# A root among the scatters, scatters across a stage's border, and shared chunks behind the tiles, in a net of eight layers

## The chip, the cores and the metric

The kernel runs on one core of a Trainium2 chip. It is one program with five engines: TensorE (PE) multiplies, VectorE (DVE) and ScalarE (ACT) work on tiles, GpSimd (POOL) does small work and issues software DMAs, SyncE (SP) issues the other DMAs. The metric is the device time of one execution in microseconds. Three runs of the kernel before took 2357.43, 2359.43 and 2361.61 us, median 2359.43.

## The reference

Eight layers follow one another on x of 8 x 512 tokens with 128 features. After each, x becomes layernorm(x + layer(x)):

```
x = LN(x + softmax attention with a sliding window(x))        # layer 0
x = LN(x + experts, capacity rule(x))
x = LN(x + gated recurrence(x))                                # layer 1
x = LN(x + ternary FFN(x))
x = LN(x + softmax attention with a chunk mask(x))             # layer 2
x = LN(x + sum_e w_e(x) * (relu(x W1_e + b1_e) W2_e + b2_e))   # layer 2, sparse FFN
x = LN(x + linear attention(x))                                # layer 3
x = LN(x + sum_e w_e(x) * (gelu(x W1_e + b1_e) W2_e + b2_e)    # layer 3, sparse FFN
         + gelu(x Ws1 + bs1) Ws2 + bs2)                        # and its shared expert
```

In both sparse FFNs a token has eight experts to choose from, w_e is a softmax over its two best logits and zero for the others. The hidden size is 512. The shared expert takes every token.

## The kernel before

x lies in eight chunks of 512 tokens (NC = 8), each of four blocks of 128 (NB = 4). Each layer is a block of its own with one instruction list for each engine; a block ends with a barrier of all engines (a DRAIN on each, and then the wait of line 74). The Norm of a chunk is shared: VectorE makes mean and variance (`ve`, line 342), POOL the root `rstd` = ve^-0.5 (`pool_root`, line 348), and VectorE scales with it (`x_new`, line 360).

**Sending tokens to experts.** The attention ahead of a sparse FFN also decides each token's two experts, chunk by chunk (the class Gate). VectorE reckons for each token two places in a DRAM table `slot_x` that is sorted by expert (`slot`, line 256). On POOL `pool_stage` (line 259) waits until all scatters of the chunk before have landed, and copies the chunk's rows into `xrow`; `pool_send` (line 268) waits for the places and issues eight indirect software DMAs, the scatters, from `xrow` to `slot_x` (line 275), each 128 rows. Each adds 16 to `sent` when it has landed. Chunk 7's stage and send are not in the attention's block but are the first thing on POOL in the FFN's block (line 2741). POOL's instructions run in the order in which they are written: in layer 2 the eight scatters of chunk 6 stand ahead of chunk 7's root, in layer 3 behind it.

**The sparse FFN** (function `sparse_ffn`, its block from line 2684). The 8192 rows in `slot_x` are worked off in 23 tiles (TILES) of 512 rows, each of one expert. Layer 3's shared expert adds eight jobs (JD = 8) that work on chunks of x directly and stand ahead of the tiles; layer 2 has none. At the block's start VectorE plans which rows and which expert each tile has (`plan`). SP loads the shared weights into the fourth of four weight buffers `ew` (line 2688), waits for the plan, loads three experts' weights (line 2703), waits for `sent` of all 64 scatters, and then loads the tiles' rows `xs` (line 2694) and the further weights as buffers come free.

A job is four steps. Each step has three products of 512 columns up and three down on TensorE (a split in high and low parts), `h` and `h_hi` on ScalarE (lines 2841, 2842) and `h_lo` on VectorE (line 3006). The next tile's rows are turned in (`TX`, line 2763) and the output of the job before last is turned out (`TY`, line 2792) between the steps. In the third step VectorE takes that output (`take_y`): a chunk's is added to `x_tok`, a tile's is copied to `ytok` (line 2958), from where POOL sends it home with four scatters to `token_y` (line 2747).

**The end of the sparse FFN.** When all tiles' scatters have landed, SP loads for each chunk the two rows of each token (`yc`, line 2731). ScalarE multiplies the second one by its weight (`weigh_second`, line 2856), VectorE merges (`combine`, from line 2972: `part`, `res`, statistics, `minus`, `ve`), POOL makes the root and `shift` (lines 2753, 2755), ScalarE scales (line 2867) and SP stores. `yc` has two buffers.

## Time and profile before

| what | value |
| --- | --- |
| median of three runs | 2359.43 us |
| profiled execution | 2352.58 us, its span 2350.9 us |
| mean granted clock of TensorE | 0.895 |
| busy share: PE, DVE, ACT, POOL | 79%, 68%, 53%, 40% |
| layer 2's attention ends, its FFN starts | 1558 us |
| layer 3's attention ends, its FFN starts | 2081 us |
| last tile's work done, merging of chunks | 2290 us to 2341 us |

A timeline has one line for a run of equal instructions: start and length in us, engine, source line, operation, output<-inputs with their sizes, and how often. In brackets stand the idle time of the engine before it and what ended that. "<-issue" means that nothing the profile shows was waited for. A name with q behind the engine (POOLq, SPq) is the engine's sequencer or queue; a line of SPq is the issue of a DMA, and its length that of a group of issues with the waits among them. DVE is VectorE, ACT ScalarE, POOL GpSimd, PE TensorE. The granted clock is a share of full speed: 1.00 is 2.4 GHz, 0.50 is 1.2 GHz. In the FFN "L_ffn_ew" is a weight buffer, "L_ffn_H" and "L_ffn_Y" are the sums of the products up and down.

### The profile page before, as it was taken

To read this page: it belongs to the slowest core of one execution; us is meant where nothing else is said; L and a number is where in the kernel's file an instruction comes from. 1 tells how busy PE (TensorE), PEld (TensorE's weight loads), DVE (VectorE), ACT (ScalarE), POOL (GpSimd) and SP (SyncE) were. 2 spreads that over 40 slices of the span, in tenths; PEclk is the share of its full clock that TensorE was granted. 3 is DMA by queue.
4 is the path that set the end of the run, shared out by engine and by line. 5 is a ranking of instruction groups with operands and counts; after the bars stand their busy time and mean duration, and the time that the engine had idled before them with its cause. 6 is when DMAs were issued, how large, how long until landed. Compare 5 with 4: busy or idle time off the path is not lost. (4 is left out here: it accounts for less than half of the span.)

```text
span 2350.9 us, 39089 instructions
## 1 busy us (share of the span) xinstructions
PE 1851.6 (79%) x11188; PEld 1364.8 (58%) x11188; DVE 1591.1 (68%) x4705; ACT 1250.7 (53%) x2205; POOL 933.0 (40%) x1279
## 2 busy tenths in 40 slices
PE   4888888488556999979999999929954877659990
PEld 3666666355335777646666666518843765547770
DVE  4888888488775556467777777637755766546774
ACT  3666666266334545446656666508854222148883
POOL 3776767198214444310011111135651033331673
PEclk6999999699667999979999999959975999879995
DMA  4111111142004455410011101035732000033653
GB/s 137 28 28 31 27 27 28 37 163 113 35 27 123 148 181 183 153 28 19 24 28 31 31 27 31 24 107 201 244 106 70 5 27 27 27 108 115 215 189 111
DMA packets 94096, 191.92 MB, mean 82 GB/s; under 512 B 15372, under 2 KB 54223, under 8 KB 86816
## 3 DMA queue, kind: packets, MB, share of 16 engines
q1 hardware_dynamic: 75712, 142.38, 18.9%
q0 software_dynamic: 18272, 48.21, 6.3%
q8 instruction: 51, 0.84, 0.1%
q14 instruction: 61, 0.50, 0.1%
HBM read 105.04 MB, written 57.72 MB: 69 GB/s over the span
## 5 line engine op out<-in xcount | busy, mean ns | idle before, releaser
L1071 ACT ACTIVATE L_attn_probs<-L_attn_SE 128x384 f32<-128x384 f32 (+1 forms) x640 | 331.2, 538 | 298.6 <-PE L_attn_SE L877 176.5
L348 POOL TENSOR_TENSOR rstd<-ve,m_half 128x4 f32<-128x4 f32 x48 | 51.9, 1081 | 668.6 <-DVE ve L342 668.3
L850 PE MATMUL L_attn_SM<-L_attn_k_head,L_attn_q_st 128*128 128x256 f32 (+2 forms) x1024 | 279.8, 347 | 38.7 <-DVE L_attn_mx L1184 16.7
L859 PE MATMUL L_attn_SE<-L_attn_qm_st,L_attn_k_head 128*128 128x256 f32 (+2 forms) x1024 | 281.2, 344 | 11.7 <-DVE L_attn_qm_st L1206 7.9
L2747 POOL DMA_INDIRECT token_y<-L_ffn_ytok,L_ffn_home x184 | 197.9, 1076 | 187.9 <-DVE L_ffn_ytok L2958 140.2
L1181 DVE TENSOR_REDUCE L_attn_mx<-L_attn_SM 128x1 f32<-128x512 f32 (+3 forms) x512 | 229.1, 484 | 63.6 <-PE L_attn_SM L869 60.6
L850 PEld LDWEIGHTS L_attn_SM<-L_attn_k_head,L_attn_q_st 128*128 128x128 f32 x1024 | 174.0, 194 | 112.6 <-DVE L_attn_mx L1184 43.3
L1184 DVE CUSTOM_DVE_ANT_0 L_attn_SM<-L_attn_SM,L_attn_max_mask 128x256 f32<-128x256 f32 (+1 forms) x512 | 187.3, 418 | 55.7 <-PE L_attn_SM L850 53.7
L3006 DVE TENSOR_TENSOR L_ffn_h_lo<-L_ffn_h,L_ffn_h_hi 128x512 fp32r<-128x512 f32 x216 | 150.8, 698 | 76.4 <-ACT L_ffn_h_hi L2842 72.6
L859 PEld LDWEIGHTS L_attn_SE<-L_attn_qm_st,L_attn_k_head 128*128 128x128 f32 x1024 | 166.5, 193 | 54.1 <-ACT L_attn_probs L1071 25.4
L2841 ACT ACTIVATE L_ffn_h<-L_ffn_H,L_ffn_ew 128x512 f32<-128x512 f32 x216 | 149.7, 693 | 83.9 <-PE L_ffn_H L485 76.8
L915 PE MATMUL L_attn_OT<-L_attn_probs,L_attn_vals 128*32 128x256 f32 (+3 forms) x2048 | 153.2, 406 | 6.8 <-POOL L_attn_probs L771 5.1
L2842 ACT ACTIVATE L_ffn_h_hi<-L_ffn_H,L_ffn_ew 128x512 fp32r<-128x512 f32 x216 | 148.9, 690 | 0.0
L770 POOL TENSOR_SCALAR_AFFINE_SELECT L_attn_probs<-L_attn_probs 128x256 f32<-128x256 f32 x256 | 105.0, 410 | 107.5 <-ACT L_attn_probs L1071 105.8
L275 POOL DMA_INDIRECT slot_x<-L_ffn_g_xrow,L_ffn_g_slot x128 | 125.5, 980 | 47.4 <-issue 30.5
L1666 DVE TENSOR_TENSOR ter_h_lo<-ter_hid,ter_h_hi 128x512 fp32r<-128x512 f32 x96 | 76.4, 799 | 91.8 <-ACT ter_h_hi L1611 91.6
L2318 POOL TENSOR_TENSOR L_ffn_acc<-L_ffn_acc,L_ffn_yw 128x512 f32<-128x512 f32 x64 | 104.1, 1658 | 38.3 <-DVE L_ffn_yw L2554 38.3
L483 PE MATMUL ter_B<-ter_h_hi,ter_w_hi 128*128 128x512 f32 x256 | 104.0, 406 | 3.3 <-DVE ter_h_lo L1666 2.4
L485 PE MATMUL ter_B<-ter_h_hi,ter_w_lo 128*128 128x512 f32 x256 | 101.5, 396 | 0.0
L484 PE MATMUL ter_B<-ter_h_lo,ter_w_hi 128*128 128x512 f32 x256 | 101.3, 396 | 0.0
L1611 ACT ACTIVATE ter_h_hi<-ter_hid 128x512 fp32r<-128x512 f32 x96 | 60.7, 632 | 67.1 <-DVE ter_hid L1678 65.1
L869 PE MATMUL L_attn_SM<-L_attn_masks,ident 128*128 128x128 bf16 x512 | 96.1, 229 | 0.0
(438 smaller groups left out, 4952.8 us busy)
## 6 DMA issues: line engine op xcount, KB each, us to landing
L_ffn_ew<-split_w SPq DMA_DIRECT2D x47, 1026.5 KB, 5.3
split_w<-es_both POOLq DMA_DIRECT2D x34, 512.0 KB, 4.9
slot_x<-es_zero SPq DMA_DIRECT2D x8, 2080.0 KB, 10.3
L_attn_k_head<-L_attn_k_st SPq DMA_DIRECT2D x256, 64.0 KB, 2.0
L_ffn_wt<-L_ffn_weight_rows SPq DMA_DIRECT2D x8, 2048.0 KB, 7.0
x_tok<-x_new SPq DMA_DIRECT2D x48, 256.0 KB, 2.3
L_ffn_xs<-slot_x SPq DMA_DIRECT2D x46, 260.0 KB
es_raw<-in_L_ffn_w POOLq DMA_DIRECT2D x34, 256.0 KB, 4.5
```

What stands on the lines that cost most here:

```text
L275: pool.indirect_dma_start(self.net.slot_x, bass.IndirectOffsetOnAxis(self.slot[:, c, i:i + 1], 0), self.xrow[:, i % NB, :], None).then_inc ...
L770: pool.affine_select(own, own, [[0, 2], [1, P]], ALU.is_ge, 0.0, base=0, channel_multiplier=-1)
L850: mm = pe.matmul(SM[s % 2][:, col:col + nb * P], q_st[g % 2][:, a * P:(a + 1) * P], k_head[g][:, r, b0 * P:(b0 + nb) * P], start=k == 0, s ...
L859: mm = pe.matmul(SE[s % NSE][:, col:col + nb * P], k_head[g][:, r, a * P:(a + 1) * P], qm_st[g % 2][:, b0 * P:(b0 + nb) * P], start=k == 0 ...
L915: mm = pe.matmul(OT[QUAD * r:QUAD * r + QUAD, u0 * P:(u0 + nu) * P], vals[:, a, GH * g + r, :], probs[(g * N + b * GH + r) % NP][:, used:u ...
L1071: act.activation(probs[(g * N + s) % NP][:, lo:hi], SE[s % NSE][:, lo:hi], ACT.Exp).then_inc(exp_done, 1)
L1181: last = dve.tensor_reduce(mx[:, GH * g + r, a:a + 1], SM[s % 2][:, used:used + nu * P], AX.X, ALU.max)
L1184: last = dve.tensor_tensor_reduce(SM[s % 2][:, used:used + nu * P], SM[s % 2][:, used:used + nu * P], max_mask[:, first:first + nu, :].rea ...
L2747: pool.indirect_dma_start(net.token_y, bass.IndirectOffsetOnAxis(home[t % 4][:, j:j + 1], 0), ytok[t % 2][:, blk(j)], None, bounds_check=2 ...
L2841: act.activation(h[u][:], H[u][:], func, bias=bias)
L2842: act.activation(h_hi[u][:], H[u][:], func, bias=bias).then_inc(h_hi_ready, 1)
L3006: dve.tensor_tensor(h_lo[u][:], h[u][:], h_hi[u][:].bitcast(F32), ALU.subtract).then_inc(h_lo_ready, 1)
```

## The change

Three edits, all in the two layers with a sparse FFN:

1. `pool_send` gets an argument that says how many of the eight scatters it issues, and the new `pool_rows` issues the others. At the end of layer 2's attention chunk 7's root now stands behind the second of chunk 6's eight scatters.
2. In layer 3's attention only four of chunk 6's scatters are issued in its block; the other four are the first instructions on POOL in the FFN's block, ahead of chunk 7's stage.
3. In layer 3's FFN four of the shared expert's chunks stand ahead of the 23 tiles and four behind them (JD = 4, REST = 4). The shared weights are loaded a second time, into the buffer that tile 19 leaves. The weighted second rows get two buffers `second` of their own (before, they used `y_sb`), and chunk 0 is merged inside the last job, ahead of the takes of the last two chunks.

```diff
-    def pool_send(self, pool, c):
+    def pool_send(self, pool, c, first=2 * NB):
...
-        for i in range(2 * NB):
+        self.pool_rows(pool, c, 0, first)
+
+    def pool_rows(self, pool, c, a, b):
+        for i in range(a, b):
             pool.indirect_dma_start(self.net.slot_x, bass.IndirectOffsetOnAxis(self.slot[:, c, i:i + 1], 0),
                                     self.xrow[:, i % NB, :], None).then_inc(self.sent, 16)
...
-                    gate.pool_send(pool, NC - 2)
+                    gate.pool_send(pool, NC - 2, 2)
                     norm.pool_root(pool, NC - 1)
+                    gate.pool_rows(pool, NC - 2, 2, 2 * NB)
...
-                    gate.pool_send(pool, c)
+                    gate.pool_send(pool, c, 2 * NB if c < NC - 2 else NB)
...
-    JD = shared * NC
-    JOBS = JD + TILES
+    JD, REST = shared * NC // 2, shared * (NC - NC // 2)
+    JOBS = JD + TILES + REST
...
-        second = y_sb
+        second = [sb(f"second{i}", [P, CH]) for i in range(2)] if shared else y_sb
...
+        def tile(j):
+            return j - JD if JD <= j < JD + TILES else None
+
+        def chunk(j):
+            return j if j < JD else j - TILES if j >= JD + TILES else None
...
-            return ew[WB - 1] if j < JD else ew[(j - JD) % WB]
+            return ew[WB - 1] if j < JD else ew[min(j - JD, TILES) % WB]
...
+                if shared:
+                    sp.wait_ge(y_staged, JD + TILES - WB + 1)
+                    sp.dma_start(ew[TILES % WB][:].bitcast(F32), net.split_w[first_expert + E]).then_inc(dense_loaded, 16)
...
             def _(pool):
+                if shared:
+                    gate.pool_rows(pool, NC - 2, NB, 2 * NB)
                 gate.pool_stage(pool, None, NC - 1)
                 gate.pool_send(pool, NC - 1)
...
+                        elif j == JD + TILES:
+                            pe.wait_ge(dense_loaded, 32)
...
                     if j:
                         stage_y(j - 1)
+                    if shared and j == JOBS - 1:
+                        weigh_second(0)
...
-                    t = j - JD
+                    t, c = tile(j), chunk(j)
                     dve.wait_ge(y_turned, j + 1)
-                    if t < 0:
-                        dve.tensor_tensor(net.x_tok[:, j, :], TY[:], net.x_tok[:, j, :], ALU.add).then_inc(y_taken, 1)
+                    if t is None:
+                        dve.tensor_tensor(net.x_tok[:, c, :], TY[:], net.x_tok[:, c, :], ALU.add).then_inc(y_taken, 1)
...
+                    if shared and j == JOBS - 1:
+                        combine(0)
                 take_y(JOBS - 2)
                 take_y(JOBS - 1)
-                for c in range(NC):
+                for c in range(shared, NC):
                     combine(c)
```

What stands in a row on POOL at the end of layer 2's attention, before (the last two lines are the block's end):

```order
L265 TENSOR_TENSOR L_ffn_g_xrow<-L_ffn_g_xrow,L_ffn_g_more_tokens 128x4
L266 COPY L_ffn_g_xrow<-x_new 128x4x128
L270 COPY L_ffn_g_xrow<-L_ffn_g_first 128x4
L275 DMA slot_x<-L_ffn_g_xrow,L_ffn_g_slot 32768x130 x8
L348 TENSOR_TENSOR rstd<-ve,m_half 128x4
L714 UNCONDITIONAL_BRANCH
L73 ISA
```

And of the change:

```order
L265 TENSOR_TENSOR L_ffn_g_xrow<-L_ffn_g_xrow,L_ffn_g_more_tokens 128x4
L266 COPY L_ffn_g_xrow<-x_new 128x4x128
L270 COPY L_ffn_g_xrow<-L_ffn_g_first 128x4
L278 DMA slot_x<-L_ffn_g_xrow,L_ffn_g_slot 32768x130 x2
L351 TENSOR_TENSOR rstd<-ve,m_half 128x4
L278 DMA slot_x<-L_ffn_g_xrow,L_ffn_g_slot 32768x130 x6
L717 UNCONDITIONAL_BRANCH
L73 ISA
```

The root has moved ahead of six of the eight scatters, and these are now the last work before the block's end.

What stands on POOL at the border inside layer 3, before, from chunk 7's root to chunk 7's scatters (the block ends in the branch and the ISA line):

```order
L348 TENSOR_TENSOR rstd<-ve,m_half 128x4
L270 COPY L_ffn_g_xrow<-L_ffn_g_first 128x4
L275 DMA slot_x<-L_ffn_g_xrow,L_ffn_g_slot 32768x130 x8
L1781 UNCONDITIONAL_BRANCH
L73 ISA
L2739 UNCONDITIONAL_BRANCH
L265 TENSOR_TENSOR L_ffn_g_xrow<-L_ffn_g_xrow,L_ffn_g_more_tokens 128x4
L266 COPY L_ffn_g_xrow<-x_new 128x4x128
L270 COPY L_ffn_g_xrow<-L_ffn_g_first 128x4
L275 DMA slot_x<-L_ffn_g_xrow,L_ffn_g_slot 32768x130 x8
```

And of the change:

```order
L351 TENSOR_TENSOR rstd<-ve,m_half 128x4
L270 COPY L_ffn_g_xrow<-L_ffn_g_first 128x4
L278 DMA slot_x<-L_ffn_g_xrow,L_ffn_g_slot 32768x130 x4
L1785 UNCONDITIONAL_BRANCH
L73 ISA
L2754 UNCONDITIONAL_BRANCH
L278 DMA slot_x<-L_ffn_g_xrow,L_ffn_g_slot 32768x130 x4
L265 TENSOR_TENSOR L_ffn_g_xrow<-L_ffn_g_xrow,L_ffn_g_more_tokens 128x4
L266 COPY L_ffn_g_xrow<-x_new 128x4x128
L270 COPY L_ffn_g_xrow<-L_ffn_g_first 128x4
L278 DMA slot_x<-L_ffn_g_xrow,L_ffn_g_slot 32768x130 x8
```

Four scatters of chunk 6 have moved behind the border, ahead of chunk 7's copy into `xrow`.

What stands on VectorE at the end of layer 3's FFN, before, from the last job's first three steps to the second chunk's merge:

```order
L3006 TENSOR_TENSOR L_ffn_h_lo<-L_ffn_h,L_ffn_h_hi 128x512 x3
L2958 COPY L_ffn_ytok<-L_ffn_TY 128x512
L3006 TENSOR_TENSOR L_ffn_h_lo<-L_ffn_h,L_ffn_h_hi 128x512
L2958 COPY L_ffn_ytok<-L_ffn_TY 128x512 x2
L2972 SCALAR_TENSOR_TENSOR L_ffn_part<-L_ffn_yc,L_ffn_w,x_tok 128x128 x4
L2979 TENSOR_TENSOR L_ffn_res<-L_ffn_part,L_ffn_y_sb 128x512
L2982 BN_STATS L_ffn_stats<-L_ffn_res 128x6 x4
L2986 BN_AGGR L_ffn_mv<-L_ffn_stats 128x2 x4
L2990 TENSOR_SCALAR L_ffn_minus<-L_ffn_mv 128x4
L2991 TENSOR_SCALAR L_ffn_ve<-L_ffn_mv 128x4
```

And of the change; the last tile's copy to `ytok` stands in the row right above these:

```order
L3028 TENSOR_TENSOR L_ffn_h_lo<-L_ffn_h,L_ffn_h_hi 128x512 x4
L2977 TENSOR_TENSOR x_tok<-L_ffn_TY,x_tok 128x512
L3028 TENSOR_TENSOR L_ffn_h_lo<-L_ffn_h,L_ffn_h_hi 128x512 x4
L2977 TENSOR_TENSOR x_tok<-L_ffn_TY,x_tok 128x512
L3028 TENSOR_TENSOR L_ffn_h_lo<-L_ffn_h,L_ffn_h_hi 128x512
L2994 SCALAR_TENSOR_TENSOR L_ffn_part<-L_ffn_yc,L_ffn_w,x_tok 128x128 x4
L3001 TENSOR_TENSOR L_ffn_res<-L_ffn_part,L_ffn_second 128x512
L3004 BN_STATS L_ffn_stats<-L_ffn_res 128x6 x4
L3008 BN_AGGR L_ffn_mv<-L_ffn_stats 128x2 x4
L3012 TENSOR_SCALAR L_ffn_minus<-L_ffn_mv 128x4
L3013 TENSOR_SCALAR L_ffn_ve<-L_ffn_mv 128x4
L2977 TENSOR_TENSOR x_tok<-L_ffn_TY,x_tok 128x512 x2
```

The last three tiles' copies stand further ahead of the merge, chunk outputs stand in their place, and two of these stand behind the first merge.

## Rows read from the trace of the kernel before

**Rows 1.** Chain that ended last, tail of the kernel: start us, us, what.

```profile
2302.47 2.09 DMA token_y<-L_ffn_ytok,L_ffn_home
...
2304.58 4.01 DMA L_ffn_yc<-token_y
```

**Rows 2.** Source view, DRAINs of block ends: ns shortest/mean/longest, first to last start.

```profile
L714 POOLq DRAIN  x2: 1722/7088/12454, 426.4 to 1537.8; - x2
...
L1781 POOLq DRAIN  x1: 11442/11442/11442, 2068.7 to 2068.7; - x1
...
L1781 DVEq DRAIN  x1: 222/222/222, 2074.2 to 2074.2; - x1
...
L2684 POOLq DRAIN  x2: 8482/8483/8484, 1783.6 to 2340.6; - x2
```

**Rows 3.** Timeline of POOL, end of layer 2's attention: start us, us, engine, line.

```profile
1535.90 0.97 POOL L275 DMA_INDIRECT slot_x<-L_ffn_g_xrow,L_ffn_g_slot  x1 [0.30 <-issue]
...
1544.53 1.05 POOL L348 TENSOR_TENSOR rstd<-ve,m_half 128x4 f32<-128x4 f32 x1
```

**Rows 4.** Timeline of POOL, border inside layer 3.

```profile
2069.49 0.96 POOL L275 DMA_INDIRECT slot_x<-L_ffn_g_xrow,L_ffn_g_slot  x1 [0.30 <-issue]
...
2074.54 0.96 POOL L275 DMA_INDIRECT slot_x<-L_ffn_g_xrow,L_ffn_g_slot  x1 [0.30 <-issue]
...
2081.12 0.20 POOL L265 TENSOR_TENSOR L_ffn_g_xrow<-L_ffn_g_xrow,L_ffn_g_more_tokens 128x4 f32<-128x4 f32 x1 [5.63 <-POOLq L74]
...
2082.82 1.17 POOL L275 DMA_INDIRECT slot_x<-L_ffn_g_xrow,L_ffn_g_slot  x1 [0.82 <-POOL L_ffn_g_xrow L270]
...
2092.41 0.97 POOL L275 DMA_INDIRECT slot_x<-L_ffn_g_xrow,L_ffn_g_slot  x1 [0.30 <-issue]
```

**Rows 5.** Timeline of POOL, tail of the kernel.

```profile
2288.31 0.98 POOL L2747 DMA_INDIRECT token_y<-L_ffn_ytok,L_ffn_home  x1 [0.58 <-issue]
...
2340.61 0.20 POOL L2755 TENSOR_TENSOR L_ffn_shift<-L_ffn_minus,L_ffn_rstd 128x4 f32<-128x4 f32 x1
```

**Rows 6.** Timeline of VectorE, end of layer 2's attention.

```profile
1536.15 0.17 DVE L342 TENSOR_SCALAR ve<-mv 128x4 f32<-128x4 f32 x1
...
1545.62 1.11 DVE L360 TENSOR_SCALAR x_new<-res,mv,rstd 128x128 f32<-128x128 f32 x4 [9.29 <-POOL rstd L348]
...
1557.04 0.17 DVE L256 CAST L_ffn_g_slot<-L_ffn_g_slot_f 128x8 uint32<-128x8 f32 x1
```

**Rows 7.** Timeline of TensorE, start of layer 3's sparse FFN.

```profile
2086.24 0.79 PE L483 MATMUL L_ffn_H<-x_hi,L_ffn_ew 128*128 128x512 f32 x1 [13.51 <-DMA L_ffn_ew<-split_w]
...
2133.84 0.60 PE L2763 MATMUL L_ffn_TX<-ident,L_ffn_xs 128*128 128x128 f32 x4
```

**Rows 8.** Timeline of SP's queue there.

```profile
2087.37 2.61 SPq L2703 DMA_DIRECT2D L_ffn_ew<-split_w  x3
...
2099.28 38.84 SPq L2694 DMA_DIRECT2D L_ffn_xs<-slot_x  x4
```

**Rows 9.** Timeline of VectorE, tail of the kernel.

```profile
2280.83 0.68 DVE L2958 COPY L_ffn_ytok<-L_ffn_TY 128x512 f32<-128x512 f32 x1
...
2286.79 0.68 DVE L2958 COPY L_ffn_ytok<-L_ffn_TY 128x512 f32<-128x512 f32 x1
...
2287.57 0.69 DVE L3006 TENSOR_TENSOR L_ffn_h_lo<-L_ffn_h,L_ffn_h_hi 128x512 fp32r<-128x512 f32 x1
...
2312.19 1.13 DVE L2972 SCALAR_TENSOR_TENSOR L_ffn_part<-L_ffn_yc,L_ffn_w,x_tok 128x128 f32<-128x128 f32 x4
...
2315.54 1.13 DVE L2972 SCALAR_TENSOR_TENSOR L_ffn_part<-L_ffn_yc,L_ffn_w,x_tok 128x128 f32<-128x128 f32 x4
...
2335.99 1.13 DVE L2972 SCALAR_TENSOR_TENSOR L_ffn_part<-L_ffn_yc,L_ffn_w,x_tok 128x128 f32<-128x128 f32 x4
```

**Rows 10.** Windows: us, busy by engine, TensorE clock, DMA share, GB/s.

```profile
2086.20:2091.50 5.30, 5.26 (x12) 4.13 (x13) 1.79 (x5) 3.55 (x6) 4.08 (x5) 0.50 0.59 170
...
2098.00:2133.00 35.00, 35.00 (x165) 28.53 (x164) 18.91 (x28) 31.65 (x53) 0.00 (x0) 1.00 0.11 31
```

More of the change, by code:

```diff
@@ L2766, in up @@
                 def up(j, u):
-                    n, t, w = j * KT + u, j - JD, weights(j)
+                    n, t, w = j * KT + u, tile(j), weights(j)
                     if u == 0:
-                        if t >= 0:
+                        if t is not None:
                             pe.wait_ge(xt_lo_ready, t + 1)
@@ L2773, in up @@
                             pe.wait_ge(dense_loaded, 16)
+                        elif j == JD + TILES:
+                            pe.wait_ge(dense_loaded, 32)
                     wait(pe, h_hi_ready, n - KT + 1)
-                    x_hi, x_lo = (xt_hi[t % 2][:], xt_lo[t % 2][:]) if t >= 0 else (net.x_hi[:, at(j)], net.x_lo[:, at(j)])
+                    x_hi, x_lo = (xt_hi[t % 2][:], xt_lo[t % 2][:]) if t is not None else (net.x_hi[:, at(chunk(j))], net.x_lo[:, at(chunk(j))])
                     product3(pe, H[u][:], cols(w, u * P, P), cols(w, EW + u * P, P), x_hi, x_lo).then_inc(h_full, 1)
@@ L2832, in stage_y, with weigh_second @@
                                    bias=w[:, EB + KT:EB + KT + 1].bitcast(F32)).then_inc(y_staged, 1)
+                def weigh_second(c):
+                    act.wait_ge(yc_loaded[c % 2], 16 * (c // 2 + 1))
+                    act.wait_ge(w_ready, 1)
+                    wait(act, yc_read, c - 1)
+                    for j in range(NB):
+                        ins = act.activation(second[c % 2][:, blk(j)], yc[c % 2][:, j, 1, :], ACT.Copy,
+                                             scale=w2[:, c * NB + j:c * NB + j + 1])
+                    ins.then_inc(second_ready, 1)
                 if gelu:
@@ L2849, in _ @@
                 stage_y(JOBS - 1)
-                def weigh_second(c):
-                    act.wait_ge(yc_loaded[c % 2], 16 * (c // 2 + 1))
-                    act.wait_ge(w_ready, 1)
-                    wait(act, yc_read, c - 1)
-                    for j in range(NB):
-                        ins = act.activation(second[c % 2][:, blk(j)], yc[c % 2][:, j, 1, :], ACT.Copy,
-                                             scale=w2[:, c * NB + j:c * NB + j + 1])
-                    ins.then_inc(second_ready, 1)
                 def scale(c):
@@ L2873, in upper @@
                     act.activation(net.x_hi[:, at(c)], XBANK[c % 2][:], ACT.Copy).then_inc(x_hi_ready, 1)
-                weigh_second(0)
+                if not shared:
+                    weigh_second(0)
                 for c in range(NC):
```

## The prediction

> **What bounds the kernel now.** The change touches three places of the last third of the run, so I read each place by itself, after the chain of waits.
>
> The chain that ended last is read first, at its tail. The last of the scatters that carry the tiles' rows home is counted as landed 2.09 us after its start at 2302.47, and only then is the first pair of rows loaded back, for 4.01 us [rows 1]. TensorE, VectorE and ScalarE are idle in that time: the end of the kernel is POOL, then a DMA, then eight chunks of merging.
>
> The source view of the DRAINs that end each block is read second. POOL's lasts 12.45 us at the end of the softmax attention, 11.44 at the end of the linear attention and 8.48 at the end of the sparse FFN [rows 2], while VectorE's at the second of them takes 0.22. A part of it is waiting for POOL's own last instruction. Attention: 1537.8 + 12.45 = 1550.25, and POOL's last instruction, the root, ends at 1544.53 + 1.05 = 1545.58 [rows 3]: 4.67 us are left. Linear attention: 2068.7 + 11.44 = 2080.14 against a last scatter that ends at 2074.54 + 0.96 = 2075.50 [rows 4]: 4.64. Sparse FFN: 2340.6 + 8.48 = 2349.1 against a last instruction that ends at 2340.81 [rows 5]: 8.3. The order shows 56, 56 and 100 software DMAs in these blocks, so the remainder is 0.083 us for each software DMA of the block: 4.67/56 = 0.083, 8.3/100 = 0.083. I take that as the rule of this trace.
>
> Then the timelines of the three places. At the end of the attention of layer 2, VectorE has its `ve` of the last chunk ready at 1536.15 + 0.17 = 1536.32 and then stands for 9.29 us, released by POOL's root [rows 6], which is queued behind all eight scatters of chunk 6 [rows 3]. VectorE's last instruction there ends at 1557.21; POOL is through its DRAIN at 1550.25. So VectorE sets this border.
>
> At the border of layer 3 it is POOL: the next block's first POOL instruction starts at 2081.12, 5.63 us after the last scatter, released by the barrier [rows 4]. TensorE has been idle for 13.51 us when it starts at 2086.24 on the shared weights [rows 7]. SP issues the expert weights at 2087.37, and the first tile's rows only at 2099.28 [rows 8]; the tile is turned in at 2133.84, after eight shared chunks in 47.6 us, 5.95 each [rows 7].
>
> **Part 1, the root between the scatters (layer 2).** Same instructions, another order. The root now follows the second scatter, which ended at 1535.90 + 0.97 = 1536.87 [rows 3], and `ve` is ready by then. It starts at 1536.9 instead of 1544.53, 7.6 us earlier, and VectorE's chain, released by it, ends at 1557.21 - 7.6 = 1549.6. POOL's work is the same sum, with one more gap of 0.3 (the gap between two scatters): it ends at 1545.9, its DRAIN at 1550.5, after VectorE. POOL is late next, and the border goes from 1557.2 to 1550.5: 6.7, or 7.0 without the gap. I take **6.8**; the ends are 6.2 (the six late scatters slowed by 0.1 each beside VectorE's chain, half of what the slow one of rows 4 shows) and 7.6 (a DRAIN that were hidden). All after it hangs on this border and moves along.
>
> **Part 2, four scatters across the border (layer 3).** POOL's last scatter in the block is now the fourth, ending at 2069.49 + 0.96 = 2070.45 [rows 4]. With 52 software DMAs the DRAIN takes 4.3: POOL is through at 2074.75 instead of 2080.14, a gain of **5.4**. VectorE's DRAIN there is over at 2074.2 + 0.2 = 2074.4 [rows 2] and would be late next, 0.3 earlier, so the bounds are 5.05 (four scatters and their gaps, 2074.54 - 2069.49, with no change of the DRAIN) and 5.7. Shared weights and plan start with the border and move by the same 5.4, and TensorE with them.
>
> What is moved must be paid for behind the border: POOL issues the four scatters (5.1 us) before it may take the last chunk's row copy, which waits until they have landed, 2.1 us after the start of the last [rows 1]. So they run from 2075.8 to 2080.8 and land near 2082; SP's expert loads, at 2087.37 - 5.4 = 2082.0, come just behind them. The last chunk's eight scatters then end at 2093.1 (2092.41 + 0.97 [rows 4], + 5.1 - 5.4), or 2094.1 with a wait of 1. SP issues the first rows between 2094.2 (1.1 us behind the last scatter's end, as in rows 1) and 2100 (5.9 behind, as before [rows 8]), and they are loaded by 2104 at the latest, with the 4.01 us of the longer load in rows 1. TensorE wants them after four shared chunks instead of eight: 2133.84 - 5.4 - 4 x 5.95 = 2104.6. So the cover is 0.6 to 5 us, and I cost this at nothing. If the cover is gone, each us late is a us of stall (the second rival).
>
> On the four scatters beside VectorE's plan: the first scatter after the border of before, which runs beside that plan, took 1.17 us (start 2082.82) against 0.96 elsewhere [rows 4]; priced so, the four cost 0.8 us more, inside the cover. The Trainium skill, page "SBUF — State Buffer", section "SBUF: two separate sides", warns that descriptors of a GpSimd DMA wait while VectorE holds the shared port, and gives 620 ns alone against 3100 beside a copy. By those figures the four would cost 10 us more (4 x 2.5, an estimate from that page), past the cover. The row of 1.17 does not agree, and I go by the row.
>
> **Part 3, four shared chunks behind the tiles.** The number of jobs is the same, 8 chunks and 23 tiles, so TensorE's work is the same; one more weight load of 1 MB goes on SP behind the last tile's, long before it is needed (it waits for the output of tile 19, three jobs ahead of its use). The gain is at the tail. I count from K, the start of VectorE's copy at the third step of the last job: 2286.79 before [rows 9]. Before, that copy is tile 20's, whose first scatter starts at 2288.31, K + 1.5 [rows 5]; twelve scatters follow until 2302.47 and the merge of chunk 0 begins at 2304.58 + 4.01 = 2308.6, K + 21.8. The merge of chunk 1 begins at 2312.19, K + 25.4 [rows 9].
>
> After, tile 22 is taken two jobs earlier, at K - 12.0 (a job without a tile to turn in: 2286.79 - 2280.83 = 5.96 [rows 9]). Its four scatters start from K - 10.5 on, 1.29 apart; the last starts at K - 6.6 and lands 2.09 later, and the rows are loaded 4.01 after that, at K - 0.5. VectorE ends the last job's last step at 2287.57 + 0.69, K + 1.5. So the merge of chunk 0 begins at K + 1.5 and lasts 3.58 (2308.61 to 2312.19). Two takes of shared chunks are behind it, 0.68 each, and between them TensorE's turn of four blocks, 0.60 [rows 7], with 0.2 for the two hand-overs. Chunk 1's merge begins at K + 1.5 + 3.6 + 0.7 + 0.8 + 0.7 = K + 7.3 instead of K + 25.4: **18.1** us. Chunks 1 to 7 go at the pace of before, 23.8 us from 2312.19 to 2335.99 [rows 9]. That is not VectorE's own pace: one merge behind another takes 3.35 (2312.19 to 2315.54), six 20.1, and up to 3.7 could be won where the loads come earlier. I take none of it. The other side is 14.4, if those loads cost another 3.7. The block has four more software DMAs: + 0.083 x 4 = **0.3** on the last DRAIN.
>
> **Sum.** 6.8 + 5.4 + 18.1 - 0.3 = 30.0 us. The profiled execution took 2352.6 us for a span of 2350.9; the median of the runs is 2359.4, 0.3% above it. On its own run the forecast is 2322.6; on the median, 2359.4 - 30.0 = **2329.4**.
>
> **Rivals.**
> *More is won.* The merges go at VectorE's own pace (3.7 more), and TensorE, idle for 8 us instead of 13.5, does not start slow: after that gap the granted clock was 0.50 (1.2 GHz) for 12 products, 0.44 us apart, then 1.00 (2.4 GHz) with 165 matmuls in 35 us, 0.21 apart [rows 10]; 12 x 0.23 = 2.7. Together 36.4: 2323. For it: one step of the six took 3.35 where their mean is 23.8/6 = 3.97 [rows 9]. Against: loads, saves and ScalarE's two steps also share that pace.
>
> *The moved scatters are caught behind the expert weights.* Of chunk 7's scatters the last ends at 2093.4, but SP's wait for all of them ends only at 2099.28, 5.9 us later instead of 1.1 as at the tail [rows 1, 4, 8]. That reads as if they were counted as landed only when the expert loads were done. Page "DMA: Bandwidth & Descriptors" of the Trainium skill, section "SWDGE vs HWDGE vs iDMA", says the two kinds have queues of their own between which an engine goes round; by it nothing would wait for the whole of a load. The trace does not agree, as far as one wait shows it. If the four land only at 2099.28 - 5.4 = 2093.9, the row copy starts then, the last scatter ends 12.3 us later (2081.12 to 2093.38) at 2106.2, counts 1.1 later, and with a load of 4.0 the rows are there at 2111.3, 6.7 us after 2104.6. The gain is 23.3: 2336.1. Against it: they start 6 us before those loads do.
>
> *Slower: TensorE stays at 1.2 GHz.* If the stall at the first tile dropped the clock as the gap ahead of 2086.24 did, and it stayed there, a job's 24 products would take 24 x 0.44 = 10.6 us instead of the job's 5.95, 4.6 more; from 6.5 jobs on all 30 us are gone, and at eight jobs the time is 2359.4 - 30 + 37 = 2366. Against it: the level rose again within 5.3 us [rows 10].
>
> *It does not do what it says.* The rows of tile 22 come home as late, relative to the end, as before (POOL behind by two tiles), the first load still follows at K + 21.8, and the tail gives nothing: 12 us, 2347. Against it: a tile's four scatters take 5.1 us of a job of 6.0 or more.
>
> **How the numbers follow.** The forecast 0.70, with a range of its own of 2325 to 2333 (ends of the parts); more won 0.10; caught scatters 0.13; it does not do what it says 0.04; slower 0.03. The range takes in the second and third: 2322 to 2338. A measurement of this kernel can tell about 0.2%, 4.7 us, from no change. All cases but the slower one lie below 2354.7: faster 0.95, within it 0.02 (the slower rival at six or seven jobs and a loss that I don't see), slower 0.03.
>
> **What would show it.** In layer 2 the root between the second and third scatter, VectorE's wait for it gone, the block's end set by POOL's DRAIN at about 1550.5. At layer 3 POOL's DRAIN ending 4.3 us after the fourth scatter; TensorE starting 5.1 us behind the border; no wait at the first tile's turn-in (a wait of 5 us there is the caught scatters). At the tail the first pair of rows loaded before VectorE is through the last job, and the merge of chunk 0 directly behind its last step. I am wrong if the rule of the DRAIN fails, if the first rows come after the fourth chunk, or if the chunks of the merge are further apart than before.

## The result

The changed kernel takes 2327.34 us (median of 4 runs, 2321.04 to 2330.30), the kernel before, on the same chip, 2358.70 (4 runs, 2357.43 to 2361.61): ratio 0.9863, 95% interval 0.9847 to 0.9879. The forecast was 2329.4. In a later comparison on one chip (4 and 9 runs) the ratio was 0.9870, 0.9851 to 0.9889.

The profiled execution of the changed kernel took 2327.57 us, its span is 2325.8. That is 25.0 less than the profiled execution before (2352.58), not 30. The time between fixed points of the two traces shows why. The points, which name the end of each stretch, are: the first scatter of chunk 6 in layer 2, the first POOL instruction of layer 2's FFN, the first product of the linear attention, the first scatter of chunk 6 there, SP's first issue in layer 3's FFN, its first product, VectorE's take in the third step of the last job, the second merge, the eighth merge, the end of the span.

| from point to point, us | before | after | first edit alone | second alone | third alone |
| --- | --- | --- | --- | --- | --- |
| start to chunk 6's scatters, layer 2 | 1534.6 | 1537.5 | 1540.4 | 1543.0 | 1541.8 |
| to layer 2's FFN (first edit) | 23.63 | 16.59 | 16.60 | 23.61 | 23.64 |
| to the linear attention's first product | 238.67 | 238.84 | 239.11 | 238.63 | 238.49 |
| to chunk 6's scatters, layer 3 | 268.72 | 270.81 | 273.56 | 268.81 | 270.94 |
| to layer 3's FFN (second edit) | 15.44 | 10.07 | 15.46 | 10.07 | 15.46 |
| to its first product | 5.20 | 5.47 | 5.27 | 5.45 | 5.14 |
| to the last job's take | 200.55 | 200.32 | 200.34 | 200.96 | 201.88 |
| to the second merge (third edit) | 25.40 | 7.34 | 25.43 | 25.38 | 6.89 |
| to the eighth merge | 23.80 | 23.49 | 23.79 | 23.50 | 23.41 |
| to the end of the span | 14.9 | 15.4 | 14.9 | 15.2 | 15.1 |

Where an edit works, its segment changes by 7.04, 5.37 and 18.06 us, and the first two segments are the same within 0.1 us, the third within 0.8, in every run that has the edit as it is. With the rest of the FFN (+0.27, -0.23, -0.31, +0.5) that is 30.2. The other 5.2 us went the other way in stretches without an edit: 2.9 ahead of the first edit, 2.1 in the linear attention, 0.2 in layer 2's FFN.

### The profile page after: what moved, and what is told of

Its sections match the earlier page's. It is cut to its first block and busy times, and to the rows that moved or that the text cites. A ratio compares the mean times of both kernels' runs of the same rounds, so it can differ in the third digit from the quotient of the medians.

```text
span 2325.8 us, 39091 instructions
## 1 busy us (share of the span) xinstructions
PE 1853.9 (80%) x11188; PEld 1366.2 (59%) x11188; DVE 1589.0 (68%) x4705; ACT 1250.2 (54%) x2205; POOL 932.7 (40%) x1279
## 5 line engine op out<-in xcount | busy, mean ns | idle before, releaser
L863 PE MATMUL L_attn_SE<-L_attn_qm_st,L_attn_k_head 128*128 128x256 f32 (+2 forms) x1024 | 281.1, 344 | 12.3 <-DVE L_attn_qm_st L1210 8.6
```

What stands on the lines that cost most here:

```text
L863: mm = pe.matmul(SE[s % NSE][:, col:col + nb * P], k_head[g][:, r, a * P:(a + 1) * P], qm_st[g % 2][:, b0 * P:(b0 + nb) * P], start=k == 0 ...
```

## The profile after

POOL at the end of layer 2's attention, in the changed kernel (timeline; to be read beside [rows 3]):

```profile
1538.84 0.97 POOL L278 DMA_INDIRECT slot_x<-L_ffn_g_xrow,L_ffn_g_slot  x1 [0.30 <-issue]
1539.84 1.05 POOL L351 TENSOR_TENSOR rstd<-ve,m_half 128x4 f32<-128x4 f32 x1
1541.08 1.10 POOL L278 DMA_INDIRECT slot_x<-L_ffn_g_xrow,L_ffn_g_slot  x1 [0.20 <-issue]
...
1547.54 0.96 POOL L278 DMA_INDIRECT slot_x<-L_ffn_g_xrow,L_ffn_g_slot  x1 [0.30 <-issue]
1554.11 0.20 POOL L265 TENSOR_TENSOR L_ffn_g_xrow<-L_ffn_g_xrow,L_ffn_g_more_tokens 128x4 f32<-128x4 f32 x1 [5.61 <-POOLq L74]
```

The root stands between two scatters and costs hardly a gap: 0.03 us ahead of it, 0.20 behind. The next block's first instruction comes 5.61 us after the last scatter, released by the barrier.

The DRAINs at the ends of the three blocks, in the changed kernel (source view, as [rows 2]; each group in its own block):

```profile
L717 POOLq DRAIN  x2: 1720/7066/12411, 427.3 to 1540.7; - x2
L717 DVEq DRAIN  x2: 224/477/730, 431.3 to 1552.5; - x2
```

```profile
L1785 POOLq DRAIN  x1: 7961/7961/7961, 2065.0 to 2065.0; - x1
L1785 DVEq DRAIN  x1: 222/222/222, 2072.4 to 2072.4; - x1
```

```profile
L2696 POOLq DRAIN  x2: 8482/8646/8809, 1779.5 to 2315.2; - x2
```

In layer 2 POOL is through at 1540.7 + 12.4 = 1553.1, VectorE at 1552.5 + 0.2 = 1552.7: POOL is late now, by 0.4. At layer 3 POOL is through at 2065.0 + 7.96 = 2073.0, 4.3 after its fourth scatter. The last FFN's DRAIN has grown from 8.48 to 8.81 with four more software DMAs in the block.

Two more borders, which the change does not touch, are set by POOL's DRAIN: the one behind the ternary FFN and the one behind layer 2's FFN (source view of the changed kernel; of the two DRAINs in the last line the first and longer one is layer 2's):

```profile
L1514 POOLq DRAIN  x1: 6636/6636/6636, 1000.4 to 1000.4; - x1
L1514 DVEq DRAIN  x1: 730/730/730, 1004.3 to 1004.3; - x1
```

```profile
L2696 DVEq DRAIN  x2: 271/498/725, 1783.3 to 2313.9; - x2
```

POOL's last instruction in the ternary FFN, a root, ends at 1001.27, and POOL is through at 1000.4 + 6.64 = 1007.1, 5.8 later: 70 x 0.083, with 70 software DMAs in that block that are all plain copies and no scatters. VectorE is through at 1005.0, 2.0 ahead. In layer 2's FFN POOL is through at 1779.5 + 8.48 = 1788.0 and VectorE at 1784.0, 4.0 ahead.

POOL, SP and TensorE at the border inside layer 3, in the changed kernel (timelines, beside [rows 4, 7, 8]):

```profile
2067.65 0.95 POOL L278 DMA_INDIRECT slot_x<-L_ffn_g_xrow,L_ffn_g_slot  x1 [0.30 <-issue]
2074.48 0.96 POOL L278 DMA_INDIRECT slot_x<-L_ffn_g_xrow,L_ffn_g_slot  x1 [5.87 <-POOLq L74]
...
2078.40 0.96 POOL L278 DMA_INDIRECT slot_x<-L_ffn_g_xrow,L_ffn_g_slot  x1 [0.31 <-issue]
2080.79 0.20 POOL L265 TENSOR_TENSOR L_ffn_g_xrow<-L_ffn_g_xrow,L_ffn_g_more_tokens 128x4 f32<-128x4 f32 x1 [1.44 <-DMA slot_x<-L_ffn_g_xrow,L_ffn_g_slot]
...
2091.87 0.97 POOL L278 DMA_INDIRECT slot_x<-L_ffn_g_xrow,L_ffn_g_slot  x1 [0.30 <-issue]
```

```profile
2079.82 2.61 SPq L2715 DMA_DIRECT2D L_ffn_ew<-split_w  x3
2095.66 10.70 SPq L2706 DMA_DIRECT2D L_ffn_xs<-slot_x  x4
```

```profile
2079.30 0.79 PE L486 MATMUL L_ffn_H<-x_hi,L_ffn_ew 128*128 128x512 f32 x1 [8.39 <-DMA L_ffn_ew<-split_w]
...
2102.07 0.60 PE L2780 MATMUL L_ffn_TX<-ident,L_ffn_xs 128*128 128x128 f32 x4
```

The four moved scatters run behind the border, beside VectorE's plan, in 0.96 to 1.09 us, and POOL waits 1.44 us for the last of them to land. The last scatter of chunk 7 ends at 2092.84, SP asks for the rows 2.8 us later, and the first tile is turned in at 2102.07 with no wait in brackets. TensorE was idle for 8.39 us instead of 13.51. One window of its start (columns as [rows 10]):

```profile
2079.30:2083.30 4.00, 4.00 (x10) 3.18 (x11) 0.69 (x1) 2.30 (x4) 1.75 (x5) 0.55 0.67 191
```

It still starts at 0.50, but is out of it within 4 us, where it took over 5 before [rows 10]. The gap did not bring the level down: the clock was at 0.50 already from 2041.93 on, 29 us ahead of the gap, when TensorE still had work of the linear attention to do (the same in the kernel before, below).

VectorE at the tail, in the changed kernel (timeline, beside [rows 9]), with SP's first load of rows and POOL's last scatter:

```profile
2279.62 0.68 DVE L2977 TENSOR_TENSOR x_tok<-L_ffn_TY,x_tok 128x512 f32<-128x512 f32 x1
...
2281.01 1.13 DVE L2994 SCALAR_TENSOR_TENSOR L_ffn_part<-L_ffn_yc,L_ffn_w,x_tok 128x128 f32<-128x128 f32 x4
...
2284.40 0.68 DVE L2977 TENSOR_TENSOR x_tok<-L_ffn_TY,x_tok 128x512 f32<-128x512 f32 x1
2286.35 0.69 DVE L2977 TENSOR_TENSOR x_tok<-L_ffn_TY,x_tok 128x512 f32<-128x512 f32 x1 [1.27 <-PE L_ffn_TY L2811]
2286.96 1.13 DVE L2994 SCALAR_TENSOR_TENSOR L_ffn_part<-L_ffn_yc,L_ffn_w,x_tok 128x128 f32<-128x128 f32 x4
...
2310.45 1.14 DVE L2994 SCALAR_TENSOR_TENSOR L_ffn_part<-L_ffn_yc,L_ffn_w,x_tok 128x128 f32<-128x128 f32 x4 [0.68 <-DMA L_ffn_yc<-token_y]
```

```profile
2275.67 7.61 SPq L2746 DMA_DIRECT2D L_ffn_yc<-token_y  x3
```

```profile
2273.26 1.29 POOL L2764 DMA_INDIRECT token_y<-L_ffn_ytok,L_ffn_home  x1 [0.30 <-issue]
...
2315.27 0.20 POOL L2772 TENSOR_TENSOR L_ffn_shift<-L_ffn_minus,L_ffn_rstd 128x4 f32<-128x4 f32 x1
```

The first merge follows the last step of the last job without a wait, 1.39 us behind the take at 2279.62; the second stands 7.34 behind it.

## The experiments

Theory: three separate gains add up; the DRAIN behind POOL's last work is 0.083 us for each software DMA of the block; scatters land 1 to 2 us after their start unless the expert loads hold them up. Rivals: a later stage gives the gains back, or the moved scatters are caught.

**Each edit alone.** The diffs are the three parts of the change, each without the other two (the third: JD, REST, `second` and the early merge).

> The first edit alone (layer 2's root behind the second scatter). If the three gains add up and POOL's DRAIN is late next: the block's border comes 6.8 to 7.0 us earlier, counted from chunk 6's first scatter (23.6 us before, 16.6 to 16.8 now), VectorE and POOL end within 1 us of each other there, and the kernel takes 2352, ratio 0.997. If the later stages give the gain back (the FFN behind it waits for something that does not move): the border moves by 7 but the ratio is 1.000.

> The second edit alone (four scatters behind layer 3's border), with all eight shared chunks still ahead of the tiles. If a DRAIN costs 0.083 us for each software DMA of the block behind POOL's last work: 52 of them, 4.3 us, and the border comes 5.4 us earlier, counted from chunk 6's first scatter (15.5 us before, 10.1 now); the rows have 24 us more cover here, so all 5.4 arrive at the end: 2353.3, ratio 0.9977. If VectorE were the later one: a gain of no more than 0.3.

> The third edit alone (four shared chunks behind the tiles, both borders as before). Tail: the second merge 7.3 us after the last job's take at its third step, instead of 25.4: 18.1 us less, less 0.3 to 0 of the DRAIN, 2340.6, ratio 0.9924. The rows are wanted 24 us earlier than before, and SP asks for them at 2099.3 as before, with 5 us to spare: no wait at the first tile's turn-in. If the rows were late there: a wait of 1 to 5 us and a ratio nearer 0.995.

Measured: 0.9973 (0.9962 to 0.9983; 2356.59 us), 0.9985 (0.9974 to 0.9995; 2358.44 us) and 0.9930 (0.9913 to 0.9948; 2346.14 us), the kernel before at 2362.47. The segments in the table are those expected: 7.03, 5.37 and, for the third, 18.5 (18.1 expected). The ratios give 6.4, 3.5 and 16.5 us, each with the expected gain in its interval (4.0 to 9.0, 1.2 to 6.1, 12.3 to 20.6), their sum 26.4. In the first, 4.8 us of the profiled run's gain went in the linear attention, 273.56 instead of 268.72. This stretch comes in three lengths in the profiled runs, near 268.7, 270.9 and 273.4, with the same work. Two of them, both of kernels with the first edit, in the stretch's second 90 us (windows of the changed kernel in the last comparison, where it takes 268.52, and of the last variant below, 273.18; columns as [rows 10]):

```profile
1881.30:1971.30 90.00, 64.92 (x406) 54.00 (x405) 62.12 (x182) 22.86 (x39) 29.23 (x36) 0.99 0.08 27
```

```profile
1876.99:1966.99 90.00, 66.89 (x399) 55.68 (x396) 58.42 (x169) 21.57 (x37) 28.23 (x35) 0.94 0.08 27
```

TensorE is granted 0.99 in the one and 0.94 in the other, and fewer matmuls fit in. Of ten profiled runs with the first edit eight lie near 273.4, the changed kernel's own two at 270.81 and 268.52; of four without it none does. Whether the edit has a part in that stays open; its ratio says that over eleven runs most of the 7 us arrive.

**Six chunks ahead, two behind.**

```diff
-    JD, REST = shared * NC // 2, shared * (NC - NC // 2)
+    JD, REST = shared * 6, shared * 2
```

> The changed kernel with six shared chunks ahead of the tiles and two behind. By the count of the tail, tile 22 is taken two jobs (12.0 us) nearer the end, the first pair of rows lands 12 us after the last job's third step instead of 0, the first merge begins there and not 1.4 us behind that step, and stands ahead of two takes that then wait for it: second merge at about 12.1 + 3.5 + 2.2 = 17.8 instead of 7.3: 10.5 us slower than the changed kernel. If it is only the overlap of POOL's scatters with the two last jobs that counts, and the rows' load hides: about 5 us slower.

Measured in one run: 2342.65 us; from the last job's take to the second merge 17.62 us, where 17.8 was counted, against 7.34 in the changed kernel. So the tail follows the count of jobs between the last tile and the end.

**The first merge behind the takes.**

```diff
-                    if shared and j == JOBS - 1:
-                        combine(0)
                 take_y(JOBS - 2)
                 take_y(JOBS - 1)
+                if shared:
+                    combine(0)
```

> The changed kernel, but chunk 0 is merged behind the last two takes instead of ahead of them. If the gain of the tail comes from the four jobs between tile 22 and the end, and the place of the first merge only fills a wait for TensorE: takes at 2.9 and 4.4 us after the last job's third step, first merge at 5.1, second at 8.5 instead of 7.3: 1.2 us slower by the tail. If the merge inside the job is what hides the load: 3 us or more slower.

Measured in one run, 2334.79 us: 8.48 us to the second merge, 1.1 more. The place of the merge is worth one microsecond of the eighteen.

**All eight scatters behind the border.**

```diff
-                    gate.pool_send(pool, c, 2 * NB if c < NC - 2 else NB)
+                    gate.pool_send(pool, c, 2 * NB if c < NC - 2 else 0)
...
-                    gate.pool_rows(pool, NC - 2, NB, 2 * NB)
+                    gate.pool_rows(pool, NC - 2, 0, 2 * NB)
```

> The changed kernel, but all eight scatters of chunk 6 stand behind layer 3's border. The border: POOL's DRAIN is no longer last, VectorE's is, 0.3 us earlier and not the 5 us of four more scatters. Behind it, if scatters land 1 to 2 us behind their start whatever else moves: chunk 7's copy at 12 us behind the border, last scatter ends at 24.2, SP asks for rows at 25.3 to 27 and TensorE waits 0 to 1.5 us at the first tile's turn-in (wanted 28.2 behind the border). If scatters are counted as landed only when the expert loads, issued 6 us behind the border, are done: the copy at 17.3, the last scatter's end at 29.4, rows asked for at 30.5 or later, and a wait of 5 us or more.

Measured in one run, 2341.71 us. POOL's DRAIN with 48 software DMAs, the last moved scatter and the chunk's copy behind it, and TensorE's first turn-in (source view, timelines of POOL and TensorE, of this kernel):

```profile
L1785 POOLq DRAIN  x1: 3975/3975/3975, 2069.3 to 2069.3; - x1
```

```profile
2089.33 0.96 POOL L278 DMA_INDIRECT slot_x<-L_ffn_g_xrow,L_ffn_g_slot  x1 [0.30 <-issue]
2095.60 0.55 POOL L265 TENSOR_TENSOR L_ffn_g_xrow<-L_ffn_g_xrow,L_ffn_g_more_tokens 128x4 f32<-128x4 f32 x1 [5.32 <-DMA slot_x<-L_ffn_g_xrow,L_ffn_g_slot]
```

```profile
2113.76 1.12 PE L2780 MATMUL L_ffn_TX<-ident,L_ffn_xs 128*128 128x128 f32 x4 [5.59 <-DMA L_ffn_xs<-slot_x]
```

The DRAIN is 3.98 us, 48 x 0.083. The border comes 10.78 us after the copy of `first` into `xrow`, against 11.07 in the changed kernel: 0.29 less, VectorE's. Behind it the landing of the last scatters takes 5.32 us of POOL's time instead of 1.44, while the expert loads run (issued at 2085.62). The copy starts 16.0 us behind the border (17.3 expected of the rival, 12 of the theory), chunk 7's last scatter ends at 29.3 (29.4 and 24.2), and TensorE waits 5.59 us (5 or more, and 0 to 1.5): the rival's numbers. So scatters are caught by the loads. The four of the change escape by little: the last has landed when POOL goes on at 2080.79, 1 us after SP asked for the expert weights at 2079.82. From start to landing they took 2.3 to 4.6 us, the last four here 6.2 to 6.8 (source view, moved scatters of the changed kernel, then the last four of this one):

```profile
DMA to landing us min/median/max: 2.3/3.3/4.6
```

```profile
DMA to landing us min/median/max: 6.2/6.6/6.8
```

The same run shows what a stall at the first tile does to TensorE's clock, the point of the slower rival (windows: the stall, from the turn-in on, and behind that; columns as [rows 10]):

```profile
2108.17:2113.76 5.59, 0.00 (x1) 0.00 (x0) 1.24 (x2) 1.18 (x3) 0.78 (x1) 0.91 0.29 68
2113.76:2119.59 5.83, 4.32 (x14) 3.33 (x15) 1.90 (x5) 1.26 (x2) 0.00 (x0) 0.50 0.40 127
2119.59:2125.59 6.00, 6.00 (x32) 4.94 (x31) 4.03 (x7) 4.20 (x7) 0.00 (x0) 1.00 0.01 2
```

The clock does fall to 0.50, for 5.8 us behind the stall, and is back at 1.00 in the first tile's job; it does not stay down.

**One expert's weights ahead of the wait, on the kernel before.**

```diff
-                for t in range(WB - 1):
-                    load_expert(t)
+                load_expert(0)
                 sp.wait_ge(gate.sent, 16 * 2 * NB * NC)
                 for t in range(XB):
                     load_rows(t)
+                for t in range(1, WB - 1):
+                    load_expert(t)
```

> The kernel before, in both sparse FFNs with only one expert's weights loaded ahead of the wait for the scatters and the other two behind the first rows. If the scatters' landing was held up by the three loads (rows asked for 5.9 us behind the last scatter's end in layer 3, before): rows are asked for 1.1 to 2.8 us behind it, 3 to 5 us earlier. In layer 3 nothing comes of it. In layer 2, which has no shared chunks ahead, the first product moves up by as much, from 22.8 to about 19 us behind the border, and the kernel gains 3 to 4 us, ratio 0.9985. If the landing takes 5.9 us of itself: rows as late as before, and no gain.

Measured: ratio 0.9985 (0.9975 to 0.9996), 2359.40 against 2363.48 us. SP's issue of the first rows in layer 2 and TensorE's first product there (SP's queue and TensorE, timelines of this kernel):

```profile
1578.08 2.54 SPq L2694 DMA_DIRECT2D L_ffn_xs<-slot_x  x3
```

```profile
1583.51 0.79 PE L483 MATMUL L_ffn_H<-L_ffn_xt_hi,L_ffn_ew 128*128 128x512 f32 x1 [1.58 <-DVE L_ffn_xt_lo L2938]
```

The border is at 1563.56: rows are asked for 14.5 us behind it (17.4 before), the first product starts at 19.95 (22.8 before). In layer 3 they are asked for 2.1 us behind the last scatter's end, 5.9 before. So the loads did hold the scatters' landing. Half is given back: the first merge in layer 2 comes 191.3 us behind the border, 192.7 before. What takes the other 1.4 us I did not follow. In layer 3 the time from the first product to the last job's take is 1.0 us longer (201.60, 200.55 before). So the segments of the profiled run account for 1.4 us less in layer 2 and little over all, and the ratio's 3.5 us (0.9 to 5.9) are not explained by them.

**Variants of the tail, on the changed kernel.** Stores on ScalarE's queue (`act.dma_start` behind `scale`, SP's loop without stores); stores one load later on SP; the last root off POOL:

```diff
-                    if c >= 2:
-                        save(c - 2)
-                for c in range(NC - 2, NC):
+                    if c >= 3:
+                        save(c - 3)
+                for c in range(NC - 3, NC):
                     save(c)
```

```diff
-                for c in range(NC):
+                for c in range(NC - 1 if last else NC):
                     pool.wait_ge(ve_ready, c + 1)
...
+                    elif last:
+                        act.wait_ge(ve_ready, NC)
+                        act.activation(root[:], ve[c % 2][:], ACT.Sqrt).then_inc(rooted, 1)
...
+                        dve.reciprocal(rstd[i][:], root[:]).then_inc(rstd_ready, 1)
+                        dve.wait_ge(rstd_ready, NC)
+                        dve.tensor_tensor(shift[i][:], minus[i][:], rstd[i][:], ALU.mult).then_inc(shift_ready, 1)
```

> The changed kernel, with the output's stores issued from ScalarE's queue and SP left with the loads of the merge alone. If the merges of chunks 1 to 7 are slower than VectorE's own 3.36 us because each load stands behind a store that waits for ScalarE: six steps in 20.2 us instead of 23.5, and the end 3 us earlier. If the loads' own 4 us set the pace: no change.

> The changed kernel, with each store of the merge issued one load later on SP (the store of chunk c - 3 behind the load of chunk c). If a load that stands behind a store which waits for ScalarE is what slows the merges: their six steps take 20.2 us at VectorE's own 3.36, instead of 23.5, and the last shift comes 3.3 us earlier. If ScalarE's work or the loads' own 4 us set the pace, 22 to 23.5, as with the stores on ScalarE's queue.

> The changed kernel, with the last chunk's root made on ScalarE (square root) and VectorE (reciprocal, shift) instead of POOL. If POOL's DRAIN of 104 software DMAs (8.6 us) runs from POOL's last instruction on and is what ends the kernel: it begins 4.3 us earlier, at chunk 6's shift, and the end of the span comes about 4 us earlier, counted from the last merge (15.35 us to the end of the span before this edit, 11 to 11.5 with it). If the stores end the kernel, or the DRAIN waits for all engines: no more than 0.5.

Measured in one run each: 2337.21, 2322.04 and 2325.16 us. With the stores on ScalarE's queue the six steps take 22.1 us, not 20.2: every other merge now waits for ScalarE, which also has a store to issue between two pieces of work (timelines of ScalarE and its queue, and of VectorE, of this kernel):

```profile
2304.01 0.38 ACTq L2894 DMA_DIRECT2D out_x<-L_ffn_x_out  x1
2304.51 1.28 ACT L2859 ACTIVATE L_ffn_second<-L_ffn_yc,L_ffn_w 128x128 f32<-128x128 f32 x4 [0.53 <-ACT L_ffn_x_out L2889]
```

```profile
2305.88 0.69 DVE L3006 TENSOR_TENSOR L_ffn_res<-L_ffn_part,L_ffn_second 128x512 f32<-128x512 f32 x1 [1.00 <-DVE L_ffn_part L2999]
```

The profile puts VectorE's wait of 1.00 down to its own `part`; that had ended at 2304.88, and what ended at 2304.51 + 1.28 = 2305.79 is ScalarE's weighing of the second row. The store's place between ScalarE's two pieces of work costs 0.53 us; that it explains the whole wait is not shown. With the stores one load later the steps take 20.81 us instead of 23.49: a load behind a blocked store was most of what slowed them. With the last root off POOL the kernel ends 11.3 us behind the eighth merge, not 15.4. POOL's last instruction and the DRAINs of POOL and SP in that kernel (timeline; source view):

```profile
2312.73 0.22 POOL L2772 TENSOR_TENSOR L_ffn_shift<-L_ffn_minus,L_ffn_rstd 128x4 f32<-128x4 f32 x1
```

```profile
L2696 POOLq DRAIN  x2: 8482/8656/8829, 1778.2 to 2312.7; - x2
L2696 SPq DRAIN  x2: 7/10/13, 1782.7 to 2320.4; - x2
```

The DRAIN is as long as before, 8.83, and starts at 2312.7 with chunk 6's shift, while the eighth merge still runs: a part of it is hidden, and none is shortened. It still ends last, at 2321.5, 1.1 us behind SP's stores.

**All of it.** The changed kernel with one expert's weights ahead of the wait, stores one load later, and the last root off POOL.

> The changed kernel once more, against the kernel before on the same chip as the next one: ratio 0.986 to 0.988, with the terms 7.0, 5.4 and 18.1 in its segments.

> The changed kernel with three more edits: one expert's weights instead of three ahead of the wait for the scatters, the store one load later, the last root off POOL. If these gains (2.8, 3.3 and 4) are independent of each other: 10 us less than the changed kernel, ratio to the kernel before 0.982. If the stores take the DRAIN's place at the end, or the rows are late at layer 3 with the other weights behind them: 5 us or less, ratio 0.984.

Measured on one chip: the changed kernel 2325.60 us, ratio 0.9870 (0.9851 to 0.9889); with the three edits 2318.13 us, ratio 0.9837 (0.9824 to 0.9851). That is 7.5 us less, and beats both kernels; the two intervals just meet. Its segments: layer 2's FFN 234.34 (239.13), six steps 20.81 (23.43), the end 11.9 (15.4), 10.9 together, in a profiled run whose linear attention took 4.7 us more. So the segments show the 10 us of independent gains, and the ratio is nearer to the 0.984 of the other expectation than to 0.982; these runs do not tell the two apart.

## Why the prediction was right

- **The border of layer 2**: 6.8 forecast, 7.04 measured. The gap of 0.3 that I charged for the root among the scatters is 0.2 (0.03 and 0.20). POOL's DRAIN is late next, as said, 0.4 behind VectorE.
- **The rule of the DRAIN** holds for numbers it was not made from: 4.3 us behind the last scatter with 52 software DMAs, 8.5 behind the last shift with 104 (2315.2 + 8.81 against 2315.47), a DRAIN of 3.98 with 48, and 5.8 behind the root with the ternary FFN's 70 plain copies. It starts from POOL's last instruction and is hidden as far as that comes early, as the variant with the last root off POOL shows; no edit of the change used that, and layer 2's FFN, where VectorE is through 4.0 us ahead of POOL, was left as it is.
- **The border of layer 3**: 5.4 forecast, 5.37 measured. The moved scatters cost TensorE no wait at the first tile, as forecast. The forecast's times are those of the run before, so I count from chunk 6's first scatter (2065.60 there, 2063.76 here): SP asked for the rows at 31.9 (28.6 to 34.4 forecast), and TensorE turned them in at 38.3 (39.0). From asking to turn-in is 6.4 us; less the 4.0 of a load the cover was about 2.4 (an estimate; 0.6 to 5 forecast, though the forecast's own times allow 6.4). The shared weights land 0.27 later beside them, which I had not counted, and from the first product to the turn-in it is 0.7 shorter (22.77 us, 23.47 with the third edit alone): TensorE was at 0.50 for 3.6 us of it, there for 5.1.
- **The scatters beside the plan** took 0.96 to 1.09 us: even the 0.8 us that I allowed from one slow row was too much. VectorE ran the plan in that time, small operations of 0.16 to 0.40 us. The Trainium skill's warning ("SBUF — State Buffer", section "SBUF: two separate sides") of a lock beside VectorE is not seen here.
- **Caught behind the loads**: rightly a rival. The mechanism is real (eight behind the border: 5.32 us of landing and a stall of 5.59), and the four of the change miss it by little, landed by 2080.8 with the loads issued from 2079.82 on. That they would land ahead of the loads, as the forecast's order had it, did not come true. The page "DMA: Bandwidth & Descriptors" of the Trainium skill, section "SWDGE vs HWDGE vs iDMA", has the engine go round between the two kinds of queue. In the run with all eight behind the border that did not keep the last four scatters from landing only 6.2 to 6.8 us after their start.
- **The tail**: 18.1 forecast, 18.06 measured; 7.3 for the second merge, 7.34 measured. The mechanism is right; that the numbers agree to 0.04 is luck, for the same stretch takes 6.88 to 7.66 in the eight runs with this edit as it is. The six steps kept their pace (23.49, 23.80 before), and the variant with later stores shows why: not the loads' length, but a load queued behind a store.
- **More is won** did not come about: the merges kept 3.9 us each, and TensorE still started at 0.50.
- **Slower** was not put to the test by the change, as TensorE did not wait at the first tile. Its premise was misread: the clock had not fallen in the gap ahead of 2086.24 but stood at 0.50 for 29 us ahead of the gap, with TensorE busy for 12 of them (window of the kernel before):

```profile
2043.73:2072.70 28.97, 12.25 (x49) 7.37 (x49) 10.86 (x63) 3.85 (x6) 15.44 (x19) 0.50 0.14 48
```

- **It does not do what it says** is out: the first merge follows the last job's last step without a wait.
- **The sum**: 30.0 forecast, 30.2 in the segments, 32.3 (28.5 to 36.1) and 30.6 (26.1 to 35.1) by the two ratios. What failed is the forecast for the profiled execution itself, 2322.6: it came out at 2327.57, since the stretches without an edit, which I held constant, differ by 5 us between two executions. The difference is to be put on the median, not on one run.

What stays open: why TensorE's granted clock in the linear attention differs from one execution to another; no run here varied that by itself.

## What to carry to other kernels

Look at what the end of a block waits for on the engine that issues software DMAs: its DRAIN was priced by their number here and counts from its last instruction, so give that engine its last instruction early, or fewer of them. Work that depends on nothing at the end (here shared chunks) belongs behind the work whose results must still travel, and the count of jobs between tells the gain in advance. An edit of a few microseconds is judged by the time between two fixed points of the trace that enclose it; the whole time of one execution moves by as much for other reasons.

## What the runs showed of the hardware

POOL's DRAIN at a block's end took 0.083 us for each software DMA issued in the block (48 to 104 scatters, or 70 plain copies), counted from POOL's last instruction, also where all had landed 40 us before, as at the tail. With three loads of 1 MB beside them POOL waited 5.3 us from the last of eight scatters' end to their landing, instead of 1.4 with four scatters ahead of the loads. TensorE, at 1.2 GHz since 29 us before, ran on at that level for 3.6 us behind a gap of 8.4 us and for 5.3 behind one of 13.5. A stall of 5.6 us that began at 2.4 GHz was followed by 5.8 us at 1.2 GHz.
